# A two-attention transformer block on one core: projections on tiles of their own, and mask triangles of two segments added in one product

### What is the reference?

```python
x = x + attn_a(layernorm(x), Wqkv, Wproj)      # 16 heads of 8; a window of 128 keys, and every 64th key
x = x + ffn(layernorm(x), W_r, W_k, W_v, mu_r, mu_k)
x = x + attn_b(layernorm(x), g, b, Wq, Wkv, q_scale, k_scale, null_kv, Wout)
x = x + ffn(layernorm(x), W_r, W_k, W_v, mu_r, mu_k)

def attn_b(x, ...):                             # 16 heads of 64
    q = l2norm(heads((layernorm(x) * g + b) @ Wq)) * q_scale
    k, v = heads(x @ Wkv)                       # k = l2norm(k) * k_scale; two learned null keys in front
    sim = 8 * q @ k.T - slope[h] * distance     # causal: later keys masked
    return softmax(sim) @ v @ Wout              # heads put side by side before Wout

def ffn(x, ...):                                # x_prev is x moved on by one position
    r = sigmoid((mu_r * x + (1 - mu_r) * x_prev) @ W_r.T)
    k = (mu_k * x + (1 - mu_k) * x_prev) @ W_k.T
    return r * (relu(k) ** 2 @ W_v.T)
```

### What does the change do?

- The second feed-forward (`BK`) works in the tile `pl` and in the PSUM tensor `peaks_b`, no longer in `scratch` and `scores_b`. P has its own layer norm tiles (`PB`) and its own `xq`. `x_f` becomes two buffers that the front writes directly, so the copy from `x_next` on ScalarE is gone. P no longer waits for `BK.f_done`. In its place stand finer waits: the ring of P in `scores_b` waits for the last exponential of the sequence before, its squares for the last product with the values, its copies into `raw` for the last `y`, and the first peak and the first write to `pl` of the next sequence wait for `BK.f_done`.
- The orders of all engines are new: `mix(BK)` at the end of Z is now woven with P and F of later sequences.
- The four triangle products of a segment are now made once for each fill. Where a fill has two segments (12 of 20), each product has 2 x 64 columns, and its output is two blocks that lie apart.

The orders of the other engines are left out below; they change in the same way as PE's.

```diff
@@ -60,33 +60,33 @@
...
     "PE": (
-        "FFFPPPPFFPPFFPPFPPFFPPPFFPPFFPFPPFFPFFPPPFFFFFPPFPFPPFPPFFPFPFPFFFPZZPFPFZFFFZPFFPZFFPFFZPFFZFPF"
-        "PFFFFZFFPFPZFPFZFZFPPPPFFZFPFPZPFFFPFFFZZFFFPFFPZZFFSSZFFFFZSSFFFZSSFZSSFZFSSFZVSSZVSSFFZVFSSZVS"
-        "SZSSZFFFFSSVFFSSVFFSSFZZVSSVFFSSFZZVFSSFFVFSSZFVFSSZZSSZFFFFVZSSFFFVZZVFFFZZVZZVFFFFFZZFFFFZZFFZ"
-        "ZZZZFFZZZFFZZZFF"),
+        "FPZFFPFFZFPFFFFZPPFPZFPPFPFZFFFZFFPPPPFFFFPFZFFPFPFFFZPFFPPFFFFZFFSSZZFFZZSSFZFSSZFFFZSSFZFFFFZS"
+        "SFVFZSSFVZFSSFZVSSZFFSSZFFSSZFFSSFZZFVFSSVSSVFFFFZZVSSFFFVSSZVFFFSSZZVSSZZFFFFFVSSFFFFZZSSVFSSFV"
+        "ZZPPPPFFVFZZFFVPPFFFVPFPZZFPPZFZFFPFPPFFPFFPFFZZZZZPFPPPFFZZZPFFFPPPFFFFPPFFPFFPFFPPFFFPFPZZZPFF"
+        "FZZFPFFFPZFFFPZF"),
...
 LAG = {
-    "SP": {"F": 282, "P": 108, "Z": 174, "S": 80, "V": 32},
-    "POOL": {"F": 125, "P": 108, "Z": 116, "S": 80, "V": 32},
-    "PE": {"F": 120, "P": 108, "Z": 117, "S": 81, "V": 32},
-    "ACT": {"F": 120, "P": 107, "Z": 118, "S": 80, "V": 32},
-    "DVE": {"F": 122, "P": 108, "Z": 119, "S": 80, "V": 32},
+    "SP": {"F": 282, "P": 108, "Z": 232, "S": 80, "V": 32},
+    "POOL": {"F": 208, "P": 108, "Z": 116, "S": 90, "V": 32},
+    "PE": {"F": 75, "P": 73, "Z": 113, "S": 81, "V": 32},
+    "ACT": {"F": 94, "P": 84, "Z": 120, "S": 80, "V": 32},
+    "DVE": {"F": 123, "P": 104, "Z": 144, "S": 80, "V": 34},
 }
@@ -200,7 +200,6 @@
         prob_a = front_space[:, 4 * S:7 * S].rearrange("p (n s) -> p n s", s=S)
 
         raw = scratch[:].rearrange("p (n s) -> p n s", s=S)
-        xq = norm_space[:, 0:S]
         rn = norm_space[:, 0:S]
         rnh, rns = [half(norm_space, S, 2 * S)[:, j, :] for j in range(2)]
 
@@ -268,8 +267,8 @@
 
         x_in = sb("x_in", [P, T, D])
         x_a = sb("x_a", [P, T, D])
-        x_next = sb("x_next", [P, T, D])
-        x_f = sb("x_f", [P, T, D])
+        x_f = sb("x_f", [P, 2, T, D])
+        xq = sb("xq", [P, S])
         x_b = sb("x_b", [P, T, D])
 
         xh_b, xl_b = sb("xh_b", [P, S], F16), sb("xl_b", [P, S], F16)
@@ -299,9 +298,6 @@
         sq = ph[:].rearrange("p n s -> p (n s)").bitcast(F32).rearrange("p (n s) -> p n s", s=S)
         pl = sb("pl", [P, RING, 1024], F16)
         rden_b = sb("rden_b", [P, T])
-
-        xn2 = x_b
-
 
         w_loaded = sem("w_loaded")
         w_staged = sem("w_staged")
@@ -387,28 +383,34 @@
         b_normed = sem("b_normed")
         b_obt = sem("b_obt")
         b_added = sem("b_added")
-        x_copied = sem("x_copied")
-
-        class Stream:
-
-            def __init__(self, name, space, banks):
+
+        class Norm:
+
+            def __init__(self, name, xn=None):
                 def own(part):
                     return sem(f"{name}_{part}")
                 self.stats = sb(f"{name}_stats", [P, T, 6])
                 self.mv = sb(f"{name}_mv", [P, T, 2])
                 self.lnv = sb(f"{name}_lnv", [P, T])
                 self.rstd = sb(f"{name}_rstd", [P, T])
-                self.xn = sb(f"{name}_xn", [P, T, D])
+                self.xn = sb(f"{name}_xn", [P, T, D]) if xn is None else xn
+                self.var_ready = own("var_ready")
+                self.rstd_ready = own("rstd_ready")
+                self.ln_ready = own("ln_ready")
+                self.turned = own("turned")
+
+        class Stream(Norm):
+
+            def __init__(self, name, space, banks, xn=None):
+                def own(part):
+                    return sem(f"{name}_{part}")
+                super().__init__(name, xn)
 
                 self.mixed = space[:, 0:2 * S].rearrange("p (k s) -> p k s", k=2)
                 self.kr, self.ka, self.ez = [space[:, j * S:(j + 1) * S] for j in range(2, 5)]
                 self.prev = space[:, 5 * S:7 * S].rearrange("p (k s) -> p k s", k=2)
                 self.gate, self.gv = self.kr, self.prev[:, 0, :]
                 self.banks = banks
-                self.var_ready = own("var_ready")
-                self.rstd_ready = own("rstd_ready")
-                self.ln_ready = own("ln_ready")
-                self.turned = own("turned")
                 self.f_xt = own("f_xt")
                 self.f_mixed = own("f_mixed")
                 self.f_k = own("f_k")
@@ -422,11 +424,14 @@
                 self.f_done = own("f_done")
 
         FR = Stream("front", front_space, [SA, TA, OA])
-        BK = Stream("back", scratch, [Z0[:, 0:512], Z0[:, 512:1024], Z1[:, 0:512]])
+        PB = Norm("proj")
+        low_space = pl[:].rearrange("p n s -> p (n s)").bitcast(F32)
+        BK = Stream("back", low_space, [Z0[:, 0:512], Z0[:, 512:1024], Z0[:, 0:512]],
+                    low_space[:, 7 * S:8 * S].rearrange("p (t d) -> p t d", t=T))
         last_sem = BK.f_done
 
         xh_a, xl_a = [FR.xn[:].rearrange("p t d -> p (t d)").bitcast(F16)[:, j * S:(j + 1) * S] for j in range(2)]
-        xqh, xql = [BK.xn[:].rearrange("p t d -> p (t d)").bitcast(F16)[:, j * S:(j + 1) * S] for j in range(2)]
+        xqh, xql = [PB.xn[:].rearrange("p t d -> p (t d)").bitcast(F16)[:, j * S:(j + 1) * S] for j in range(2)]
 
 
 
@@ -511,15 +516,16 @@
         EACH = {a_proj: 8, a_hi: 8, a_stacked: 8, a_masked: 4, a_keys: 13, xh_ready: 1, xl_ready: 1, xg_ready: 1, va_proj: 1,
                 va_ready: 1, vg_proj: 1, vg_ready: 1, a_filled: len(SLOTS_A), a_peak: len(UNITS_A), a_gpeak: T - 2, a_lift: T,
                 a_lifted: T, a_scored: len(UNITS_T), a_exp: len(UNITS_T), a_gexp: T - 2, a_pv: len(UNITS_T), a_ot: T,
-                a_normed: T, a_oat: T, a_added: T, x_copied: 1,
+                a_normed: T, a_oat: T, a_added: T,
                 b_xh: 1, b_xl: 1, xq_hi: 1, xq_lo: 1, b_proj: 16, b_raw: 16, b_sq: 16, b_ss: 4, b_clamped: 2, b_rn: 2, b_rns: 2,
                 b_fan: 16, b_norm: 16, b_nhi: 16, b_nlo: 16, vb_proj: 8, vb_hi: 8, vb_lo: 8, b_filled: len(SLOTS_B),
                 b_null: 2, b_peak: NFILL, b_lift: 2, b_aug: 2, b_nt: 2, b_nexp: 2, b_pnh: 2, b_pnx: 2, b_scores: NFILL,
                 b_exp: NFILL, b_phi: NFILL, b_plo: NFILL, b_pv: H, b_normed: H, b_obt: PAIRS, b_added: 1}
-        for st, norms in ((FR, 2), (BK, 3)):
-            EACH.update({st.var_ready: norms, st.rstd_ready: norms, st.ln_ready: norms + 1, st.turned: norms, st.f_xt: 2,
-                         st.f_mixed: 2, st.f_k: 1, st.f_r: 1, st.f_relu: 1, st.f_e: 1, st.f_e1: 1, st.f_gate: 1, st.f_ka: 1,
-                         st.f_v: 1, st.f_done: 1})
+        for st, norms, mixes in ((FR, 2, 1), (PB, 2, 0), (BK, 1, 1)):
+            EACH.update({st.var_ready: norms, st.rstd_ready: norms, st.ln_ready: norms + mixes, st.turned: norms})
+            if mixes:
+                EACH.update({st.f_xt: 2, st.f_mixed: 2, st.f_k: 1, st.f_r: 1, st.f_relu: 1, st.f_e: 1, st.f_e1: 1, st.f_gate: 1,
+                             st.f_ka: 1, st.f_v: 1, st.f_done: 1})
         each = {s.num: n for s, n in EACH.items()}
         now = [0]
 
@@ -886,6 +892,8 @@
                         f = n // 2
                         if n % 2:
                             pool.wait_ge(b_phi, at(b_phi, f + 1))
+                            if f == 0 and now[0] > 0:
+                                pool.wait_ge(BK.f_done, at(BK.f_done, 0))
                             for j in range(4):
                                 s = slice(256 * j, 256 * j + 256)
                                 ins = nc.gpsimd.tensor_tensor(pl[:, f % RING, s], pf[:, f % 3, s], ph[:, f % RING, s], ALU.subtract)
@@ -1062,6 +1070,8 @@
                     def free_ring(m):
 
                         if m < 0:
+                            if now[0] > 0:
+                                pe.wait_ge(b_exp, at(b_exp, 0))
                             return
                         kind, a = RING_P[m]
                         if kind == "turn":
@@ -1074,6 +1084,8 @@
                     def b_sum(k):
                         g, kind = k // 2, k % 2
                         pe.wait_ge(b_sq, at(b_sq, 4 * k + 4))
+                        if k == 0 and now[0] > 0:
+                            pe.wait_ge(b_normed, at(b_normed, 0))
                         if k == 2:
                             pe.wait_ge(b_clamped, at(b_clamped, 1))
                         for b in range(4):
@@ -1107,7 +1119,7 @@
                             m = RING_P.index((kind, a))
                             free_ring(m - 2)
                         if kind == "turn":
-                            turn_x(BK, a + 1, xn2 if a else BK.xn, R[m % 2])
+                            turn_x(PB, a + 1, PB.xn, R[m % 2])
                         if kind == "qk":
                             b_qk(a, R[m % 2])
                         if kind == "sum":
@@ -1122,12 +1134,31 @@
                     def free_peaks(m):
 
                         if m == 0:
+                            if now[0] > 0:
+                                pe.wait_ge(BK.f_done, at(BK.f_done, 0))
                             return
                         while SLOTS_B[m - 1][0] == "y":
                             m -= 1
```

(121 more changed lines are left out.)

### What did one profiled run look like?

How to read it: one execution, slowest core, us unless ns; L and a number is a source line. 1 busy time by engine, 2 the same in 40 slices (tenths; PEclk the granted TensorE clock), 3 DMA queues, 4 the chain that set the end, 5 groups by cost and what they waited for, 6 DMA issues and landing times.

```text
span 2935.2 us, 84453 instructions
## 1 busy us (share of the span) xinstructions
PE 2585.4 (88%) x34932; PEld 1625.4 (55%) x34932; DVE 1949.4 (66%) x4280; ACT 1784.5 (61%) x2791; POOL 1462.9 (50%) x2448
## 2 busy tenths in 40 slices
PE   2769899898999989899898989989898998989777
PEld 0335647465564746557474664747456474655636
DVE  6267584867858486684857758485775848577473
ACT  1246657575665756567585666757566575756545
POOL 3026536363562736447273654727365373736436
PEclk9879999999999989899999999999999999989879
DMA  1000000000000000000000000000000000000000
GB/s 40 1 4 2 9 2 6 5 3 9 2 9 1 6 5 2 9 2 6 5 6 5 2 9 1 6 5 6 5 2 9 2 6 5 6 5 2 5 1 6
DMA packets 20567, 16.41 MB, mean 6 GB/s; under 512 B 1857, under 2 KB 19937, under 8 KB 20065
## 3 DMA queue, kind: packets, MB, share of 16 engines
q1 hardware_dynamic: 20192, 11.02, 1.3%
HBM read 6.82 MB, written 4.19 MB: 4 GB/s over the span
## 4 chain that ended last, share of the span: by engine, by line
PE 75%; DVE 15%; ACT 5%; issue 2%; POOL 1%; DVEq 0%; ACTq 0%
PE scores_b L1178 11%; PE out_a L993 4%; PE scores_a L971 4%; PE peaks_b L1244 4%; PE peaks_a L935 3%; PE scores_a L974 3%; PE scores_b L536 3%; PE peaks_a L939 3%; PE out_b L1210 3%; PE out_b L1212 3%; PE out_b L1211 3%; PE scores_b L537 3%; PE scores_b L538 3%; PE peaks_b L1139 2%; PE peaks_b L1239 2%
## 5 line engine op out<-in xcount | busy, mean ns | idle before, releaser
L891 POOL TENSOR_TENSOR pl<-scratch,ph 128x256 f16<-128x256 f32 x1280 | 819.5, 677 | 226.5 <-ACT ph L531 226.5
L881 POOL TENSOR_TENSOR kql<-scratch,kqh 128x256 f16<-128x256 f32 x512 | 325.4, 676 | 879.1 <-ACT kqh L531 879.1
L847 POOL TENSOR_TENSOR km<-front_space,head_rows 96x256 f16<-96x256 f16 x512 | 297.0, 620 | 336.8 <-DVE front_space L1527 240.1
L1325 ACT ACTIVATE front_space<-scores_a 128x512 f32<-128x512 f32 x448 | 265.9, 593 | 233.3 <-PE scores_a L974 232.8
L1625 DVE TENSOR_REDUCE tops<-peaks_b 128x2 f32<-128x1024 f32 (+2 forms) x384 | 320.8, 863 | 116.1 <-PE peaks_b L1148 115.3
L1406 ACT ACTIVATE scratch<-scores_b 128x1024 f32<-128x1024 f32 x320 | 327.4, 1023 | 112.5 <-PE scores_b L1188 91.0
L1473 DVE TENSOR_REDUCE amin<-peaks_a 128x2 f32<-128x512 f32 (+1 forms) x448 | 305.9, 683 | 75.9 <-PE peaks_a L939 73.0
L531 ACT ACTIVATE ph<-scratch 128x1024 f16<-128x1024 f32 x320 | 337.7, 1055 | 4.2
L1210 PE MATMUL out_b<-vbh,ph 128*128 128x65 f16 x2560 | 284.8, 194 | 0.0
L1212 PE MATMUL out_b<-vbh,pl 128*128 128x65 f16 x2560 | 284.2, 193 | 0.0
L1211 PE MATMUL out_b<-vbl,ph 128*128 128x64 f16 x2560 | 283.7, 192 | 0.0
(11 more groups left out here) (319 smaller groups left out, 6749.7 us busy)
## 6 DMA issues: line engine op xcount, KB each, us to landing
x_in<-in_L_attn_a_x SPq DMA_DIRECT2D x16, 256.0 KB, 2.9
out<-x_b SPq DMA_DIRECT2D x16, 256.0 KB, 2.3
kqh<-in_L_attn_b_Wkv SPq DMA_DIRECT2D x1, 1024.0 KB, 4.9
scratch<-in_L_attn_b_Wq SPq DMA_DIRECT2D x1, 512.0 KB
wout<-in_L_attn_b_Wout SPq DMA_DIRECT2D x1, 512.0 KB
scratch<-in_L_attn_a_Wqkv SPq DMA_DIRECT2D x1, 192.0 KB
nv_sb<-in_L_attn_b_null_kv SPq DMA_DIRECT2D x12, 4.0 KB
wproj<-in_L_attn_a_Wproj SPq DMA_DIRECT2D x1, 64.0 KB
```

Of the source, the lines that this page charges most:

```text
L847: ins = nc.gpsimd.tensor_tensor(km[0:ROWS, kt % 3, g * GR + j:g * GR + j + 2, :], ka4[0:ROWS, g, kt * P:(kt + 1) * P].unsqueeze(1).broadca ...
L881: ins = nc.gpsimd.tensor_tensor(kql[:, a % 8 // 4, pair_of(a), s], raw[:, a % 8, s], kqh[:, a % 8 // 4, pair_of(a), s], ALU.subtract)
L891: ins = nc.gpsimd.tensor_tensor(pl[:, f % RING, s], pf[:, f % 3, s], ph[:, f % RING, s], ALU.subtract)
```

### What were the times without the change?

| | before |
|---|---|
| time, median of 3 runs | 2933.9 us |
| the profiled execution's own time | 2937.34 us |
| its span in the trace | 2935.2 us |
| TensorE matmul (PE) busy | 2585.4 us (88%) |
| VectorE (DVE), ScalarE (ACT), GpSimd (POOL) busy | 1949.4, 1784.5, 1462.9 us |
| mean granted TensorE clock | 0.945 of full |
| chain that ended last, by engine | PE 75%, DVE 15%, ACT 5% |
| PE busy of 1570 to 1580 us (clock 0.96) | 4.39 of 10 us |
| PE busy of 1580 to 1590 us (clock 0.87) | 9.73 of 10 us |
| PE busy of 1660 to 1710 us (clock 1.00) | 49.92 of 50 us |
| PE busy of 40 to 190 us, the first sequence alone | 93.51 of 150 us |

### What happened to the run time?

The kernel now needs 6.5% less time.

The kernel after takes 2744.6 us (median of 4 runs, 2740.3 to 2745.5) against 2934.4 us before in the same comparison. The ratio is 0.9349 with a 95% interval of 0.9333 to 0.9365: 190 us less, twice the forecast of 96 us.

The account below looks back on a forecast made before the run. TensorE was taken to bound the kernel except at the seam between two sequences. Seam, front and clock 97 us (6.5 us x 15), plus 4 for triangles, minus 5 for pipeline depth: 96 us less, 2838 us, between 2785 and 2915 us.

Parts of the forecast that it names:

- The waits at the seam: Seam between two sequences: four TensorE waits, 111.1 us over 16 sequences, 6.9 us each; some 5 us of each won.
- The clock and the waits of the front: At the seam: some front waits for VectorE (1 to 2 us each) fill, granted clock falls less; 1.5 us together.
- The triangles: Fills with merged triangle products: 0.12 us before, about 0.11 us after for two segments; 4 us saved in all.
- The depth of the pipeline: First sequence alone and last one's tail stay as they are; perhaps 5 us lost to the deeper pipeline.
- The way to the other side: Projections and front: TensorE stands behind VectorE and ScalarE, 2 us net more waiting per sequence, about 2965 us; slower: 0.13.

### Why the prediction had the right mechanism and half of the size

The measured cause of the 190 us: TensorE works through the seam between two sequences, where it used to stop. In the trace it is idle for 104.8 us less and busy for 91.8 us less, together the 196.6 us by which the span fell; and of the 91.8 us the granted clock accounts for 87.3 us. It took the new order to get there: with the new tiles, the finer waits and the joined triangles, but the old order of steps, the kernel took 2930.9 us against 2937.0 us. By the program's waits the tiles are what allows that order (not run); alone, in the old order, tiles, waits and triangles together bring 0 to 8 us.

- **The waits at the seam** were taken as the thing to win, 5 of 6.9 us a sequence. That step held: the four waits, of the second feed-forward's chain and of the projections' layer norms, fell from 111.1 to 25.4 us, which is 5.4 us for each of 16 sequences. The feed-forward's own chain became longer (27.6 us for 14.7 us at one seam), and TensorE hardly waits for it any more.
- **The clock and the waits of the front** (attention a and the first feed-forward) got 1.5 us a sequence together, 22 us in all. This is the step that failed: the term was the right one, and its size was not. The rest of the idle time fell by 104.8 - 85.7 = 19.1 us, about what was allowed for both (the front's largest wait fell by 38.4 us, and other waits of the front took half of that back), so nothing was left of the term for the clock. Weighted with TensorE's busy time, the clock's loss (the time that the work would have been shorter at full clock) fell from 121.4 to 34.1 us, 87.3 us or 5.5 us a sequence. The page before pointed at it: a mean granted clock (the share of full speed that TensorE was allowed) of 0.945 over 2935.2 us is 161 us of full-speed time not granted, and 121.4 us of that fell on time in which TensorE was busy, because the clock falls after the pause and stays down while the next work runs. The stretches that were read, 10 us each with clocks of 0.83, 0.96 and 0.87, add up to 1.7 + 0.4 + 1.3 = 3.4 us for their seam; both terms together were put at less than half of that. And that seam was the mildest: weighted with busy time it lost 3.2 us, the others up to 6.8 us.
- **That the clock is a cost and not only a sign** was shown by filling the pauses of the old kernel with products that nobody reads: clock 0.945 to 0.982, time 32 to 43 us down, though no wait and no order was changed. There the work of TensorE became 88.9 us shorter, and 48.5 us of that was lost again to waits and to the added products. In the new order the idle time did not rise in exchange for the 91.8 us of busy time; it fell by 104.8 us as well. How much of the 190 us would vanish if only the clock fell again was not measured; the filled pauses gave 32 to 43 us in the old order, and the sum over the trace gives 87 us.
- **The rule on the page.** The Trainium skill, page "TensorE: Matmul & The Clock Gate", section "HAM oscillation — how this bites in real kernels", describes this pattern: a wait between two bursts of products sends the array back to half clock, the next burst starts slow, and it is paid again in every round. The trace agrees, with two spells at half clock (about 3.4 us each) at the seam that was looked at closely, and the same product starting 0.42 us after the last in them and 0.23 us outside. In that page's example the waits are for DMA; here they are for VectorE.
- **The triangles** were put at 4 us. With the products made for each segment again the kernel took 2741.2 us against 2744.6 us, no difference that can be seen; two segments hold TensorE for 0.22 us apart and 0.21 us joined. The 1,536 products fewer bring nothing here, where the columns stay the same.
- **The depth of the pipeline** was to cost 5 us. The last addition of the first sequence's front starts at 161.4 us (163.0 before), and from that of the last sequence's front to the end of the span it takes 179.8 us (180.7 before): no cost can be seen. The first sequence's second feed-forward does end 20.7 us later, but the pace of the fronts does not show it. In the sum the 5 us of cost that did not come and the 4 us of the triangles that did not come cancelled, by luck.
- **The way to the other side**, TensorE standing behind VectorE and ScalarE in the newly shared stretch, came only in small pieces: the largest waits that are new or grew are 17.9 us (3.5 before) before the products of the front's own feed-forward, 13.4 us for the addition that ends attention a, and 12.3 us for a copy on ScalarE, about 1 us a sequence each, though VectorE is busy for 27.75 of 30 us there (1472 to 1502 us).

### What carries over to other kernels?

Before pricing the waits that a change removes, price the clock: (1 - mean granted clock) x span (161 us here) bounds the full-speed time lost to it, the stretches just behind each pause show where, and several rounds of the loop should be read, as they differ (3.2 to 6.8 us here). In this kernel own buffers for two stages brought 0 to 8 us until each engine's order let one run while the other waits, and the order could not be changed until the buffers allowed it, so judge the two as one change. When products of a matrix engine are joined, compare the time from their start to the next product's start, not their number or the busy time of their group.

### What did the runs show of the hardware?

VectorE became busy for 61 us more (1949.4 to 2010.6 us) though it runs 4,280 instructions in both kernels. The layer norms' last step shows where, first before, then after (min/median/max ns); in each, two lines for the projections, then one for the second feed-forward:

```profile
L1435 DVE TENSOR_SCALAR back_xn<-x_f,back_mv,back_rstd x64: 335/344/2906, 183.2 to 2780.7; 128x128 f32<-128x128 f32 x64
L1435 DVE TENSOR_SCALAR x_b<-back_xn,back_mv,back_rstd x64: 339/342/346, 190.3 to 2784.8; 128x128 f32<-128x128 f32 x64
L1435 DVE TENSOR_SCALAR back_xn<-x_b,back_mv,back_rstd x64: 341/650/652, 343.6 to 2919.3; 128x128 f32<-128x128 f32 x64
```

```profile
L1453 DVE TENSOR_SCALAR proj_xn<-x_f,proj_mv,proj_rstd x64: 349/710/2493, 171.8 to 2573.0; 128x128 f32<-128x128 f32 x64
L1453 DVE TENSOR_SCALAR proj_xn<-proj_xn,proj_mv,proj_rstd x64: 342/651/698, 178.6 to 2578.0; 128x128 f32<-128x128 f32 x64
L1453 DVE TENSOR_SCALAR pl<-x_b,back_mv,back_rstd x64: 341/343/368, 353.6 to 2722.1; 128x128 f32<-128x128 f32 x64
```

Before, the projections' two ran at the seam while GpSimd was idle (at 1573.06 and 1577.66 us, with GpSimd busy for 0.00 us from 1570 to 1590 us), and the median was 344 and 342 ns. After, they run earlier, while GpSimd makes its masks and its low halves; in the kernel after GpSimd is at work without a break from 1447.86 to 1456.39 us, and four of them take 4.42 us there, from 1449.56 us. The median is 710 and 651 ns. The feed-forward's norm went the other way. Before, it ran beside GpSimd (1558.21 us, with GpSimd at work from 1554.55 to 1568.48 us) with a median of 650 ns; after, with GpSimd idle (1477.78 us; idle from 1467.89 to 1495.40 us), the median is 343 ns. The Trainium skill, page "SBUF — State Buffer", section "Who interferes with whom", says that some VectorE instructions that read and write SBUF take a port pair that GpSimd uses too, and that one of the two then waits for the whole of the other's instruction. The trace agrees in that the same instruction is twice as long beside GpSimd, in both kernels and whichever norm it is; no run here moved GpSimd's work alone, so the cause was not shown by itself. What it cost was not measured. TensorE's wait for the projections' norms is 19.6 us over the span, less than the 36.7 us before; but the norm of the front's own feed-forward, whose median went from 336 to 710 ns an instruction, with four in each sequence, stands right before the wait that grew from 3.5 to 17.9 us.
